# Moving the epsilon and shift arithmetic of the last two normalisations from VectorE to GpSimd, and copying the units' weights with a two-operation instruction

**Profile.** One profiled execution on the slowest core, in us unless ns is written; L12 is line 12 of the kernel. 1 busy time (PEld: TensorE's weight loads), 2 busy tenths in 40 slices (PEclk: granted clock), 3 DMA queues, 4 the chain that ended last, 5 costly groups with the idle time before them and its releaser, 6 DMA issues.

```text
span 727.6 us, 19343 instructions
## 1 busy us (share of the span) xinstructions
PE 597.2 (82%) x6294; PEld 521.2 (72%) x6308; DVE 564.1 (78%) x1708; ACT 474.4 (65%) x966; POOL 479.4 (66%) x655
## 2 busy tenths in 40 slices
PE   1578899998999578999999999999888999968400
PEld 0277777887799457888888888888777888857300
DVE  3989999999985676687887878797568766687775
ACT  4667788888855566687777777777436555546415
POOL 6267777887774475454688778775547776676743
PEclk9789999999999769999999999999899999999755
DMA  6711221122223442533311010000212333631141
GB/s 176 217 12 22 24 26 23 22 23 23 24 39 95 160 157 115 191 136 146 141 32 37 22 33 19 22 18 30 75 55 83 94 105 99 185 90 45 45 129 58
DMA packets 113107, 55.39 MB, mean 76 GB/s; under 512 B 70625, under 2 KB 103841, under 8 KB 113025
## 3 DMA queue, kind: packets, MB, share of 16 engines
q1 hardware_dynamic: 103984, 25.46, 15.6%
q10 hardware_dynamic: 4496, 19.02, 6.7%
q0 software_dynamic: 4544, 9.84, 3.9%
HBM read 21.25 MB, written 33.05 MB: 75 GB/s over the span
## 4 chain that ended last, share of the span: by engine, by line
PE 54%; DVE 18%; ACT 11%; issue 10%; DMA 3%; POOL 2%; SPq 1%; ACTq 0%; DVEq 0%; POOLq 0%
PE PS L1191 15%; PE PS L988 10%; PE PS L1099 5%; PE PS L1109 4%; DVE PS L1890 3%; PE PS L1280 2%; DVE W_raw L2265 2%; ACT W_raw L1550 2%; DVE bn L1843 2%; PE PS L1297 2%; DMA W_raw<-in_L_ffn_W_dram 2%; ACT X L1478 1%; PE PS L1299 1%; PE PS L1282 1%; PE PS L1298 1%
## 5 line engine op out<-in xcount | busy, mean ns | idle before, releaser
L988 PE MATMUL PS<-prod,ident 128*128 128x144 f32 x1024 | 136.8, 293 | 8.9 <-DVE hctx L1870 8.6
L988 PEld LDWEIGHTS PS<-prod,ident 128*128 128x128 f32 x1024 | 131.1, 195 | 16.7 <-issue 9.5
L759 POOL TENSOR_TENSOR prod<-prod,v 128x2048 f32<-128x2048 f32 x32 | 117.5, 3672 | 33.0 <-ACT prod L1394 33.0
L1191 PE MATMUL PS<-W_raw 128*72 128x128 f32 x1024 | 128.5, 280 | 4.6 <-issue 2.8
L1191 PEld LDWEIGHTS PS<-W_raw 128*72 128x72 f32 x1024 | 114.9, 146 | 10.0 <-issue 6.5
L2153 DVE TENSOR_REDUCE m<-PS 128x8 f32<-128x1024 f32 x64 | 78.0, 1218 | 42.6 <-PE PS L1109 42.5
L879 POOL DMA_INDIRECT ys<-W_raw,ids x78 | 77.7, 996 | 35.3 <-issue 17.7
L819 POOL DMA_INDIRECT xs<-Y,spot_u x64 | 64.1, 1002 | 25.4 <-issue 14.4
L2265 DVE SCALAR_TENSOR_TENSOR W_raw<-PS,W_raw 128x512 f16<-128x512 f32 x78 | 51.3, 688 | 34.0 <-ACT W_raw L1616 34.0
L1890 DVE TENSOR_REDUCE PS<-pair_sq 128x128 f32<-128x1024 f32 x64 | 75.0, 1218 | 0.0
L1550 ACT ACTIVATE W_raw<-PS 128x1024 f32<-128x1024 f32 x64 | 65.8, 1028 | 7.8 <-issue 5.3
(11 more groups left out here) (320 smaller groups left out, 1538.0 us busy)
## 6 DMA issues: line engine op xcount, KB each, us to landing
xs<-pad ACTq DMA_DIRECT2D x16, 1152.0 KB, 4.6
Y<-xs SPq DMA_DIRECT2D x39, 144.0 KB
W_raw<-ys SPq DMA_DIRECT2D x16, 256.0 KB, 3.7
W_raw<-in_L_ffn_W_dram SPq DMA_DIRECT2D x1, 2048.0 KB
shuffle<-hctx SPq DMA_DIRECT2D x32, 64.0 KB, 3.0
Y<-shuffle SPq DMA_DIRECT2D x32, 64.0 KB, 1.8
cs<-in_ctx_dram SPq DMA_DIRECT2D x8, 256.0 KB, 2.9
out_dram<-W_raw SPq DMA_DIRECT2D x8, 256.0 KB, 2.3
```

The costliest lines, as they stand in the source:

```text
L759: pool.tensor_tensor(rows[:, :, 0:D].rearrange("p t (d h) -> p t d h", d=HD), a.broadcast_to((P, H, HD, H)), v.broadcast_to((P, H, HD, H)) ...
L988: last = pe.matmul(PS[:, 6, 0:TC], ident[:], prod2[:, i % 2, TC * t:TC * (t + 1)], start=(t == 0), stop=(t == H - 1))
L1191: last = pe.matmul(PS[0:HO, 7, a * P:(a + 1) * P], v_frame[:, i % 2, a, HO * n:HO * (n + 1)], PT[:, i % 2, 8 * a + n, :], start=(n == 0), ...
```

**Timings so far.**

| what | value |
|---|---|
| time, median of 3 (lowest to highest) | 730.71 us (730.0 to 732.24) |
| profiled execution: its time, its span | 729.38 us, 727.6 us |
| busy over the span: TensorE, VectorE, ScalarE, GpSimd | 82%, 78%, 65%, 66% |
| granted TensorE clock, mean | 0.937 |
| chain of waits, by engine | PE 54%, DVE 18%, ACT 11%, issue 10%, DMA 3%, POOL 2% |
| busy in tenths, last 6 of 40 slices (18.2 us each), TensorE | 9 6 8 4 0 0 |
| the same, VectorE | 6 8 7 7 7 5 |

**Computes.**

```python
logits = jnp.einsum('bsd,ed->bse', tgt, Wr) + br
top_v, top_i = jax.lax.top_k(logits, 2)
top_w = jax.nn.softmax(top_v, axis=-1)
...
h = jax.nn.relu(jnp.einsum('bsd,efd->bsef', tgt, W1) + b1)
o = jnp.einsum('bsef,edf->bsed', h, W2) + b2
tgt2 = jnp.einsum('bsed,bse->bsd', o, router_w)
y = _layer_norm(tgt + tgt2, gamma, beta)      # (x - mu) * rsqrt(var + 1e-5) * gamma + beta
...
x = _layernorm(tgt + y)                       # the second of the "last normalisations"
```

**Change tried.** GpSimd now does four small operations where it did one: it adds epsilon to the variance, takes the power, multiplies by the mean and multiplies by minus one, each waiting for the one before, and signals ScalarE directly. VectorE stops after the last `bn_aggr` and neither adds epsilon nor makes the shift, nor waits for the power. The weights' copy becomes a `scalar_tensor_tensor` of the weights with themselves: times 1.0, then the maximum with the same value.

```diff
--- before.py
+++ after.py
@@ -432,10 +432,8 @@
...
-        ve3_ready = ctx.enter_context(nc.semaphore("ve3_ready"))
-        rstd3_ready = ctx.enter_context(nc.semaphore("rstd3_ready"))
-        ve4_ready = ctx.enter_context(nc.semaphore("ve4_ready"))
-        rstd4_ready = ctx.enter_context(nc.semaphore("rstd4_ready"))
+        mv3_ready = ctx.enter_context(nc.semaphore("mv3_ready"))
+        mv4_ready = ctx.enter_context(nc.semaphore("mv4_ready"))
         o4_ready = ctx.enter_context(nc.semaphore("o4_ready"))
         stored = [ctx.enter_context(nc.semaphore(f"stored{n}")) for n in range(4)]
 
@@ -879,10 +877,16 @@
                     pool.indirect_dma_start(ys[:], bass.IndirectOffsetOnAxis(ap=ids[:, j % KD, s:s + 1].bitcast(U32), axis=0),
                                             ou[j % OD][:, s, :], None).then_inc(sent[j % OD], 16)
 
-            def invert(t, ve, rstd, was_ready, ready):
+            def last_scales(t, mv, ve, rstd, shift, was_ready, ready):
 
                 pool.wait_ge(was_ready, t + 1)
-                pool.tensor_tensor(rstd[:, t % 4], ve[:, t % 4], half[:, 0:TB], ALU.pow).then_inc(ready, 1)
+                ch(pool.tensor_tensor(ve[:, t % 4], mv[:, t % 4, :, 1], norm_eps[:], ALU.add))
+                ch.settle()
+                ch(pool.tensor_tensor(rstd[:, t % 4], ve[:, t % 4], half[:, 0:TB], ALU.pow))
+                ch.settle()
+                ch(pool.tensor_tensor(shift[:, t % 4], mv[:, t % 4, :, 0], rstd[:, t % 4], ALU.mult))
+                ch.settle()
+                pool.tensor_tensor(shift[:, t % 4], shift[:, t % 4], minus_one[:], ALU.mult).then_inc(ready, 1)
 
             def add_beta(t):
 
@@ -892,12 +896,12 @@
 
             def center(t):
 
-                invert(t, ve3, rstd3, ve3_ready, rstd3_ready)
+                last_scales(t, mv3, ve3, rstd3, shift3, mv3_ready, shift3_ready)
                 add_beta(t)
 
             def finish(t):
 
-                invert(t, ve4, rstd4, ve4_ready, rstd4_ready)
+                last_scales(t, mv4, ve4, rstd4, shift4, mv4_ready, shift4_ready)
 
             number_rows(T - 2)
             for i in range(TB):
@@ -1848,6 +1852,17 @@
                 if minus_mean is not None:
                     step(dve.tensor_scalar(minus_mean[:], mv[:, :, 0], -1.0, None, ALU.mult))
                 dve.tensor_scalar(ve[:], mv[:, :, 1], 1e-5, None, ALU.add).then_inc(ready, 1)
+
+            def last_stats(z, bn, mv, ready):
+
+                for i in range(TB):
+                    step(dve.bn_stats(bn[:, i, :], z[:, i, :]))
+                settle_apart()
+                for i in range(TB):
+                    last = dve.bn_aggr(mv[:, i, :], bn[:, i, :])
+                    if i < TB - 1:
+                        step(last)
+                last.then_inc(ready, 1)
 
             def norm_apply(o, z, mv, rstd):
                 for i in range(TB):
@@ -2247,7 +2262,8 @@
                 dve.wait_ge(unit_in[j % XD], 16 * (j // XD + 1))
                 if j >= KD:
                     sent_by(dve, j - KD)
-                step(dve.tensor_copy(w_rows[:, j % KD, :], xu[j % XD][:, :, D + 1]))
+                weights = xu[j % XD][:, :, D + 1]
+                step(dve.scalar_tensor_tensor(w_rows[:, j % KD, :], weights, 1.0, weights, ALU.mult, ALU.max))
                 settle()
                 dve.tensor_tensor(ids[:, j % KD, :], xu[j % XD][:, :, D].bitcast(I32), unused_ids[:, j, :], ALU.min
                                   ).then_inc(ids_ready, 1)
@@ -2276,13 +2292,7 @@
                 dve.tensor_tensor(z, z, X[:, TB * t:TB * t + TB, :], ALU.add).then_inc(y_summed, 1)
                 dve.wait_ge(y_summed, t + 1)
                 need(dve, n3_ready, t - 3)
-                norm_stats(z, bn3[:, t % 4], mv3[:, t % 4], ve3[:, t % 4], ve3_ready)
-
-            def center(t):
-
-                dve.wait_ge(rstd3_ready, t + 1)
-                dve.scalar_tensor_tensor(shift3[:, t % 4], mv3[:, t % 4, :, 0], -1.0, rstd3[:, t % 4], ALU.mult, ALU.mult
-                                         ).then_inc(shift3_ready, 1)
+                last_stats(z, bn3[:, t % 4], mv3[:, t % 4], mv3_ready)
 
             def scale_rows(t):
 
@@ -2294,13 +2304,7 @@
                 step(dve.tensor_tensor(z, z, X[:, TB * t:TB * t + TB, :], ALU.add))
                 settle()
                 need(dve, o4_ready, t - 3)
-                norm_stats(z, bn4[:, t % 4], mv4[:, t % 4], ve4[:, t % 4], ve4_ready)
-
-            def finish(t):
-
-                dve.wait_ge(rstd4_ready, t + 1)
-                dve.scalar_tensor_tensor(shift4[:, t % 4], mv4[:, t % 4, :, 0], -1.0, rstd4[:, t % 4], ALU.mult, ALU.mult
-                                         ).then_inc(shift4_ready, 1)
+                last_stats(z, bn4[:, t % 4], mv4[:, t % 4], mv4_ready)
 
             for j in range(2):
                 keep_ids(j)
@@ -2329,32 +2333,19 @@
                 if j == 8:
                     write_table(1)
                 t, n = divmod(j - FIRST_FINAL, FINAL_STEP)
-                if 0 <= t - 1 < EARLY and n == 0:
-                    finish(t - 1)
                 if 0 <= t < EARLY and n == 0:
                     sum_rows(t)
-                if 0 <= t < EARLY and n == 1:
-                    center(t)
                 if 0 <= t < EARLY - 1 and n == 2:
                     scale_rows(t)
             scale_rows(EARLY - 1)
-            finish(EARLY - 1)
             sum_rows(4)
             sum_rows(5)
-            center(4)
             sum_rows(6)
-            center(5)
             scale_rows(4)
             sum_rows(7)
-            center(6)
             scale_rows(5)
-            finish(4)
-            center(7)
             scale_rows(6)
-            finish(5)
             scale_rows(7)
-            finish(6)
-            finish(7)
```

**Estimate beforehand.** It took VectorE, alternating with ScalarE, to bound 634 to 681 us, and VectorE, ScalarE and GpSimd's replies to decide from 697 us. Savings of 3.7 + 1.0 - 0.6 = 4.1 us gave 726.6 us, range 723.3 to 730.5.

**Effect.** The edit hardly moved the run time (+0.2%).

| | before | with the change |
|---|---|---|
| time, median of 42 each | 730.68 us | 732.06 us |
| ratio to before, 95% interval | | 1.002, 1.0012 to 1.0029 |
| profiled execution: span | 727.6 us | 728.0 us |

The change costs 0.2%, about 1.4 us (interval 0.9 to 2.1 us). The forecast was 4.1 us faster, and the measured median lies outside its range.

A forecast was written before the change was run, and what follows sets the result against it.

The forecast's parts named there:

- The tail: From 697 us to the end: GpSimd's eight scales and four beta additions, roughly cancelled by savings elsewhere, 0 us.
- VectorE's savings and an earlier start of ScalarE: In the tail, with ScalarE starting earlier on tile 6: roughly cancel GpSimd's added work and held-up operations, net 0.
- way to a slower time: Copy still waits for GpSimd, giving back 3.7 us; GpSimd bounds the tail, adding 3 us: 733 us; slower given 0.11.
- The copy: Weights' copy, three long instances on the chain: two-operation form avoids waiting for power and finishes before beta, saving 3.7 us.
- Epsilon and shift on VectorE: Tiles 0 to 3: dropping these operations from VectorE takes small pieces from the chain, saving 1.0 us.
- longer scales: Three more GpSimd operations per scale, some 0.8 us with gaps; one scale before the last scatters costs about 0.6 us.
- The sum: Whole kernel: 3.7 + 1.0 - 0.6 = 4.1 us faster, with 0 for the tail.

**Why the prediction was wrong.**

In this part a scale is what GpSimd does for one normalisation of a tile: the power alone before, with the change epsilon, power and two multiplications. The tail is the time from VectorE's first addition for tile 4 to the end, some 35 us.

**The main cause of the outcome.** The change made the kernel 1.4 us slower because it made GpSimd the bound of the tail, which lost more than the earlier tiles gained. With only tiles 4 to 7 changed, the kernel was slower by a ratio of 1.0041 (3.0 us; interval 1.8 to 4.2); with the whole change except tiles 4 to 7, it was faster by a ratio of 0.998 (1.5 us; interval 0.2 to 2.7). Within these intervals the two add up to the 1.4 us of the whole. The forecast had tail 0 and the rest -4.1.

**The tail (predicted 0, measured +3.0 us).** The forecast knew that GpSimd would have more to do and that its small operations can be held up, and then took VectorE's savings and an earlier start of ScalarE to cancel that roughly, without a count: 0. That is the step that failed first. The new operations were counted at 0.2 us, and a hold was read from a row for the power alone. Here is what one of the new operations, the first multiplication, cost (source line with minimum, median, maximum ns over 16 instances; the second one has 198, 200 and 725):

```profile
L887 POOL TENSOR_TENSOR shift<-mv,rstd x16: 198/200/722, 638.7 to 720.2; 128x4 f32<-128x4 f32 x16
```

The median is the 0.2 us that was counted, the maximum is three and a half times that, and six of the ten long ones of the two multiplications lie in the tail. From 692 to 728 us the 24 new small operations took 9.1 us, 0.38 us each; the count at 0.2 us would have been 4.8. GpSimd's busy time there went from 15.27 to 23.08 us, and between 695 and 722 us it waited for VectorE eight times before and once with the change. Once an engine never waits, what the others save is idle time: VectorE's busy time fell by 2.0 us in that stretch (23.65 to 21.69) and none of it was seen. Taking work off GpSimd again gave less than its busy time would say: without the second multiplication in tiles 4 to 7 the tail was 1.0 us shorter in the trace, and the timed runs (ratio 1.002 to the kernel before, as for the change) do not tell the two apart. With less on GpSimd three of VectorE's operations, where it had been one, were held beside beta for 1.7 us instead of 0.68: by the trace the two engines then bound the tail together.

The forecast's way to a slower time had two halves. GpSimd becomes the bound of the tail, +3 us: that happened, and the price lies within the measured 1.8 to 4.2. The copy's hold of 3.7 us stays: that did not happen. The tail's half alone would have given 726.6 + 3 = 729.6 us. That 732.1 came out, close to the forecast's 733, is luck: some 2.6 us more were lost ahead of the tail than the sum had, as told below.

**The copy (predicted -3.7 us).** The forecast named two things, the new form and a later start of beta, and put the gain down to the form. The price was right (3.8 us up to tile 3 when beta alone was moved), the form worth nothing. The multiply-and-maximum form put in alone gave a ratio of 1.0001, with instances of 1.81, 1.29 and 1.29 us still held; with a plain copy inside the change there was no hold in the last stage either (at most 0.26 us) and the time stayed (1.0016 against 1.002). What ends the hold is the place of beta in GpSimd's order. In the kernel before beta stands right behind the power with nothing to wait for, and VectorE's copy was held until beta's end, even when it came half a microsecond before beta's recorded start. Moving beta behind the next scatter, and nothing else, brought the copy to 0.16 us and the kernel to 726.75 us beside 730.52, a ratio of 0.9939. In the change epsilon ahead of the power and the two multiplications behind it put beta 1.85 us after the scale's start, and the copy was over by then. The Trainium skill, "SBUF — State Buffer", section "SBUF: two separate sides", says that a VectorE operation with two SBUF inputs and a GpSimd operation that reads SBUF take the same port pair in turn and block each other for a whole instruction. By that rule the new form can be blocked beside beta for beta's length, and the runs agree: 1.29 us beside a beta of 1.26 us. The plain copy, with one SBUF input, was held just as long (1.29 and 1.30 us). The forecast had expected the new form to pass the power: it does, at 0.15 us, where no beta stands right behind, and so does the plain copy, at 0.16.

**Epsilon and shift on VectorE (predicted -1.0), longer scales (predicted +0.6).** From VectorE's first addition for tile 0 to that for tile 3 the change wins 2.94 us (44.35 to 41.41), where moving beta alone wins 3.80: the copies' hold goes, and 0.9 us of it is lost on net. VectorE's small savings are not to be seen there, since ScalarE waits for GpSimd's second multiplication, which comes after four operations instead of one. Counted from the first addition, ScalarE starts on tile 0 after 6.50 us before (640.07 less 633.57), after 5.48 with the change (639.26 less 633.78) and after 4.84 with beta alone moved (641.05 less 636.21). Then 1.79 us more are lost between tile 3 and the last scatter (9.67 to 11.46), three times the 0.6 us that one scale had been charged with. This belongs to the moved operations of tiles 0 to 3: the stretch took 11.45 to 11.47 us in the four kernels that have them and 9.59 to 9.68 in the four that do not. Where in the stretch it goes is read from one trace. In program order this stretch has two scales: the second one of tile 2, whose multiplications took 0.35 and 0.65 us beside VectorE's additions instead of 0.2, then a unit's two scatters, and behind them the first one of tile 3, whose statistics had been ready since 677.93 us and whose scale began at 679.15:

```profile
675.58 0.35 POOL L887 TENSOR_TENSOR shift<-mv,rstd 128x4 f32<-128x4 f32 x1
...
676.01 0.65 POOL L889 TENSOR_TENSOR shift<-shift,minus_one 128x4 f32<-128x4 f32 x1
...
676.83 1.03 POOL L877 DMA_INDIRECT ys<-W_raw,ids  x1 [0.16 <-issue]
...
677.65 0.28 DVE L1862 BATCH_NORM_AGGREGATE mv<-bn 128x2 f32<-128x6 f32 x3
678.17 0.96 POOL L877 DMA_INDIRECT ys<-W_raw,ids  x1 [0.30 <-issue]
...
679.15 0.21 POOL L883 TENSOR_TENSOR ve<-mv,norm_eps 128x4 f32<-128x4 f32 x1
```

So 2.94 less 1.79 leaves 1.15 us ahead of the tail in the traces, and 1.5 us in the timed runs, where the forecast had 4.1.

**The sum.** Predicted -3.7 - 1.0 + 0.6 + 0 = -4.1. Measured: about -1.5 ahead of the tail, +3.0 in it. GpSimd's new work was priced as one scale in front of the scatters and in the main sum never added up for the tail: with the change eight scales of 1.8 to 3.4 us and four betas of 1.2 us fill the 25 us from 695.7 to 720.6.

**What to carry to other kernels.**

Work moved to an engine that waits often is free only as long as it still waits afterwards: add up that engine's operations in the stretch, at the durations they have beside their neighbours, before counting anything the first engine saves. When an instruction takes ten times its median, look at what the other engine has queued with no wait in between, and first try to move that; here a reordering of one addition won 0.6% (726.75 us beside 730.52), where a new form of the copy won nothing and a new division of work lost 0.2%.

**What the runs showed of the hardware.**

- A VectorE copy of 128x2 values was held for 1.81 to 1.83 us when GpSimd had a power and a 128x512 addition queued without a wait between them, and took 0.16 us at the same distance from the power's start when a scatter was queued instead. Its hold thus began some 0.5 us before the recorded start of the addition. The plain form (one SBUF input) and the two-input form were held alike. Whether the addition takes the port while the power still computes, or its record starts late, is open. The Trainium skill, in the section named above, lets whoever starts first keep the ports for the whole instruction; by the recorded starts that does not account for this half microsecond. That the power held the ports does not account for it either, since both forms ran in 0.15 to 0.16 us inside a power elsewhere. Nor does the rule account for the other long copies, which by the records started 0.01 us ahead of beta and were held all the same.
- GpSimd is held too: its 128x4 additions and multiplications took up to 0.73 us instead of 0.2 when they started beside VectorE's 128x512 additions or multiplications, and the power 1.37 to 1.54 instead of 1.01.
- The tail of the unchanged division of work took 32.3 us in two traces and 33.9 to 34.2 us in two others. In the longer ones the rows for tile 5 came 0.4 us or more later, and VectorE's second addition for it then stood beside beta for 1.77 us in the kernel before.
- The first addition of tile 0, ahead of which nothing is changed but the copy's form, started between 633.6 and 636.5 us in the eight traces. That spread of 2.9 us is larger than the effect, so only differences between events of one trace could be compared; between kernels that are alike in a stretch they repeated within 0.3 us up to the last scatter, but for one of 0.5 us.
